# First two items normalised on VectorE, item 0 scored into two bank pairs, fewer fillers

## The chip, the cores and the metric

The kernel runs on all eight cores of one Trainium2 chip. Each core does the whole computation for its own part of the batch, with no exchange between cores. The metric is the device time of the slowest core, in microseconds (us).

## The reference, cut to what matters

Two decoder layers on x of shape (32, 64, 128) and a context of the same shape. Self-attention and cross-attention have 16 heads of 8 numbers, and the scores are over the 64 tokens of a batch row:

```python
x = x + _L0_attn_ref(_layernorm(x, axis=-1), L0_attn_w_qkv, L0_attn_b_qkv, L0_attn_ln_gamma, L0_attn_ln_beta)
x = x + _L0_xattn_ref(_layernorm(x, axis=-1), ctx_1024, ctx_1024, L0_xattn_w_q, ...)
x = x + _L0_ffn_ref(_layernorm(x, axis=-1), L0_ffn_gate_w, ...)       # 8 experts, 2 chosen, and a shared one
x = x + _L1_attn_ref(_layernorm(x, axis=-1), L1_attn_Wkqv, ...)       # causal
x = x + _L1_xattn_ref(_layernorm(x, axis=-1), ctx_1024, ctx_1024, L1_xattn_Wq, ...)
x = x + _L1_ffn_ref(_layernorm(x, axis=-1), L1_ffn_w1, ...)           # quantised, with a convolution
```

The change touches the start of the first of these: layer norm, projections to queries and keys, scores, and their row maxima.

## The kernel before, in words

**Items.** The first two blocks are computed for all 32 batch rows. Two tiles of 128 tokens make a pair of tiles, and there are 8 pairs. An item is one pair in one block: items 0 to 7 are self-attention, items 8 to 15 cross-attention. What follows the 16 items (experts and the whole second layer) works on the core's own pair of tiles.

**The pipeline.** The items go through a software pipeline written out by hand: each engine runs a loop over steps `i` from -3 to 17 (`pipe_pe`, `pipe_act`, `pipe_dve`, `pipe_pool`), and in step `i` it does one stage of several items. Every engine works strictly in the order of its list, and semaphores tie the lists together. Below, TensorE is PE, VectorE is DVE, ScalarE is ACT, GpSimd is POOL; the queue that starts the loads is SP.

**One item's way.** In order:

- Statistics on DVE (`in_stats`, `in_mv`), step k-3.
- The factors on POOL: `in_vareps`, then the power for `in_rstd`, then `in_negmean` and `in_shift`.
- The normalised tokens `xn` on ACT (L1601, an activation with scale and bias).
- A transpose on PE into `psK` (L1788), copied by ACT to `xT`.
- The projections on PE (L345, `pipe_project`), copied by ACT to `kT` and `qT` (L2016, L2017).
- The head masks: `kx` on POOL (L2086; for item 0 on DVE, L2091) and `qx` on POOL (L2097). Each spreads 128x256 to 128x1024 by multiplying with a mask, so that each matmul sees one head of a group.
- The "natural" scores on PE into the two banks `psS` (L1829), half by half: the second half has to wait until DVE has taken the row maxima of the first half from the same banks (L1650).
- The maxima transposed on PE (L1880, `pipe_max_transpose`, one for each item), then the transposed scores less the maxima into `psT` (L1846, L1838), the exponential on ACT (L2024) and the product with the values on PE (L1893).

**The order around the change.** In POOL's step `i` stand: key mask of item i+1, query mask of item i, factors of item i+3, the bias sum `plusbias` of item i+2. In ACT's: exponential of i-2 (second half), `xT` of i+2, exponential of i-1 (first half), `xn` of i+3, `kT` and `qT` of i+2, values of i.

**Fillers.** `keep_clock(pe, n)` (L338) issues n bf16 matmuls on a tile of ones whose result nobody reads. They stand at the start (26), before the transposes of item 1 (4), before the projections of items 0 and 1 (5 each), and in steps 0 and 1 between the halves of the scores (8 each).

## Time and profile before

| | |
|---|---|
| time, median of 3 runs | 228.13 us (225.61 to 228.21) |
| the profiled execution's own time | 228.39 us |
| span of its slowest core (core 1) | 226.6 us |
| what lies around the span | 1.79 us |
| busy: PE, DVE, ACT, POOL | 93%, 67%, 59%, 54% |
| spans of the eight cores | 222.7 to 226.6 us |

The span runs from the first to the last instruction of a core. The granted clock is the share of full speed that TensorE got: 1.00 is 2.4 GHz and 0.50 is 1.2 GHz. All other times below are counted from the start of a core's span. A busy share is an average over stages with different limits; which wait ends last is read in the stage itself.

### The profile page before, as it was taken

The numbers are of one execution on the slowest core, as the hardware profiler recorded it, in microseconds if no ns is written. First come the engines' busy times: TensorE is split into PE (matmuls) and PEld (weight loads), VectorE is DVE, ScalarE is ACT, GpSimd is POOL, SyncE is SP. The second block draws the span as 40 slices with busy tenths as digits, with TensorE's granted clock in tenths as the row PEclk, the third lists the DMA queues.
The fourth block names the chain that finished last, engine by engine and source line by source line (L and its number), as shares of the span: only waits on it lengthen the run. The fifth ranks groups of instructions, "written<-read, shape, count | busy, mean of one in ns | idle before, by whom it ended". The sixth has DMA issues, their size and how long they took to land.

```text
span 226.6 us, 8299 instructions; the slowest of 8 cores (222.7 to 226.6 us)
## 1 busy us (share of the span) xinstructions
PE 210.6 (93%) x3468; PEld 150.0 (66%) x3468; DVE 151.1 (67%) x415; ACT 132.8 (59%) x259; POOL 122.2 (54%) x169
## 2 busy tenths in 40 slices
PE   8697989999999999999999999999999898888895
PEld 5454666666676777776777667598677666657653
DVE  4546744988888988868667737785788138754633
ACT  2545655777566887776567546475468227672052
POOL 8588876888888887996564110341740066320100
PEclk9999967999999999999999999999999999999999
DMA  4435354453342000000000000000000000000000
GB/s 94 166 135 166 118 171 105 141 160 104 90 147 61 4 3 3 3 4 3 3 3 6 3 3 3 0 3 0 3 3 3 3 0 0 3 0 3 0 0 23
DMA packets 3636, 9.86 MB, mean 43 GB/s; under 512 B 400, under 2 KB 1296, under 8 KB 3600
## 3 DMA queue, kind: packets, MB, share of 16 engines
q1 hardware_dynamic: 3600, 9.34, 13.7%
q8 instruction: 27, 0.44, 0.8%
q14 instruction: 9, 0.07, 0.1%
HBM read 9.21 MB, written 0.13 MB: 41 GB/s over the span
## 4 chain that ended last, share of the span: by engine, by line
PE 64%; DVE 15%; POOL 6%; ACT 6%; issue 5%; DMA 2%; SPq 0%; POOLq 0%; ACTq 0%; DVEq 0%
PE psO L1893 12%; PE psS L1829 8%; PE psT L1838 6%; PE psK L345 6%; PE psV L1816 3%; PE psS L345 3%; DMA x<-x_tiles 2%; PE psK L338 2%; PE psQ L345 2%; DVE maxes L1650 2%; PE psV L1921 2%; PE psO L452 2%; PE psK L1788 1%; POOL kx L2086 1%; PE psT L345 1%
## 5 line engine op out<-in xcount | busy, mean ns | idle before, releaser
L1650 DVE TENSOR_REDUCE maxes<-psS 128x16 f32<-128x1024 f32 x32 | 39.0, 1218 | 16.1 <-PE psS L1829 15.9
L1829 PE MATMUL psS<-kx,qT 32*64 32x256 f32 x512 | 35.6, 390 | 0.6 <-DVE maxes L1650 0.5
L2086 POOL TENSOR_TENSOR kx<-kT,w_A 128x1024 f32<-128x1024 f32 x15 | 28.4, 1893 | 14.2 <-ACT kT L2016 14.1
L1838 PE MATMUL psT<-qx,kT 32*64 32x256 f32 x512 | 34.3, 381 | 0.0
L2097 POOL TENSOR_TENSOR qx<-qT,w_A 128x1024 f32<-128x1024 f32 x16 | 30.3, 1893 | 2.5 <-PE psT L1838 2.5
L2024 ACT ACTIVATE shifted<-psT 128x1024 f32<-128x1024 f32 x16 | 16.4, 1022 | 14.0 <-PE psT L1838 14.0
L2024 ACT ACTIVATE probs<-psT 128x1024 f32<-128x1024 f32 x16 | 16.4, 1023 | 10.9 <-PE psT L1838 10.8
L1838 PEld LDWEIGHTS psT<-qx,kT 32*64 32x64 f32 x512 | 20.2, 134 | 3.4 <-issue 0.2
L1829 PEld LDWEIGHTS psS<-kx,qT 32*64 32x64 f32 x512 | 16.4, 132 | 7.2 <-issue 4.9
L1893 PEld LDWEIGHTS psO<-vbd,probs 128*64 128x64 f32 x512 | 17.0, 143 | 5.9 <-issue 5.9
L1601 ACT ACTIVATE xn<-x,in_shift,in_rstd 128x128 f32<-128x128 f32 x32 | 14.0, 485 | 9.8 <-POOL in_shift L1594 9.7
L1893 PEld LDWEIGHTS psO<-vbd,shifted 128*64 128x64 f32 x512 | 16.2, 138 | 5.2 <-issue 4.9
L1893 PE MATMUL psO<-vbd,probs 128*64 128x18 f32 x512 | 18.6, 216 | 0.0
L338 PE MATMUL psK<-ones 128*128 128x256 bf16 x124 | 16.1, 273 | 2.7 <-DVE esums L807 1.7
L1893 PE MATMUL psO<-vbd,shifted 128*64 128x18 f32 x512 | 17.8, 212 | 0.1
L318 POOL TENSOR_TENSOR rstd<-vareps,minus_half 128x2 f32<-128x2 f32 x3 | 2.1, 697 | 27.9 <-DVE vareps L312 27.9
L338 PE MATMUL psO<-ones 128*128 128x256 bf16 x91 | 14.5, 308 | 1.0 <-POOL plus_round L2175 1.0
L338 PEld LDWEIGHTS psK<-ones 128*128 128x128 bf16 x124 | 11.4, 99 | 5.2 <-DVE esums L807 2.2
L1846 PE MATMUL psT<-maxT,maxsel 32*64 32x512 bf16 x128 | 13.3, 403 | 0.6 <-ACT probs L2024 0.6
L2035 ACT ACTIVATE vbd<-psV 64x256 f32<-64x256 f32 x32 | 12.6, 395 | 2.0 <-PE psV L1816 1.6
L1670 DVE TENSOR_TENSOR maxT<-psQ,w_A 128x512 bf16<-128x512 bf16 x16 | 11.0, 685 | 3.4 <-PE psQ L1880 3.3
L1584 POOL TENSOR_SCALAR c_vareps<-c_mv 128x2 f32<-128x2 f32 x8 | 1.7, 214 | 21.3 <-DVE c_mv L1576 21.3
(357 smaller groups left out, 465.3 us busy)
## 6 DMA issues: line engine op xcount, KB each, us to landing
w_D<-weights_D SPq DMA_DIRECT2D x4, 477.5 KB, 3.6
w_F<-weights_F SPq DMA_DIRECT2D x3, 512.0 KB, 3.7
context<-ctx_T SPq DMA_DIRECT2D x2, 512.0 KB, 3.6
w_D<-weights_D SPq DMA_DIRECT2D x2, 477.0 KB, 4.5
w_C<-weights_C SPq DMA_DIRECT2D x2, 418.5 KB, 3.3
x<-x_tiles SPq DMA_DIRECT2D x1, 640.0 KB, 6.8
w_C<-weights_C SPq DMA_DIRECT2D x1, 419.0 KB, 3.3
x<-x_tiles SPq DMA_DIRECT2D x3, 128.0 KB, 5.4
```

Of the source, the lines that this page charges most:

```text
L338: nc.tensor.matmul(bank[:, 0:2 * P], halves[:, 0:P], halves, start=True, stop=True)
L345: last = nc.tensor.matmul(to[r, :], stationary[:, r], moving, start=start, stop=stop)
L1601: nc.scalar.activation(b.xn[:, a, :], src(a), ACT.Identity, bias=b.shift[:, a, :], scale=b.rstd[:, a, :]).then_inc(n.normed.sem, 1)
L1650: nc.vector.tensor_reduce(maxes[:, k % 2, 2 * half:2 * half + 2, 0:2 * HG], psSS[:, :].rearrange("p (g r m) -> p g r m", g=2, m=S), AX.X, ...
L1829: last = nc.tensor.matmul(psS[g % 2][o:o + 64, (b // 2) * 256:(b // 2) * 256 + 256], qT4[rows_of(g), k % 4, batch(b)], kx2[rows_of(g), k % ...
L1838: last = nc.tensor.matmul(psT[g % 2][64 * e:64 * e + 64, n * 256:n * 256 + 256], kT4[rows_of(g), k % 4, batch(b)], qx2[rows_of(g), k % 2, ...
L1846: nc.tensor.matmul(psT[g % 2][64 * e:64 * e + 64, :], maxsel[rows_of(g), e, :], maxT[rows_of(g), k % 2, :, :, :].rearrange("p n h q -> p ( ...
L1893: last = nc.tensor.matmul(psO[64 * n:64 * n + 64, head * 2 * VW:(head + 1) * 2 * VW], ring[:, g, n * 256 + h * S:n * 256 + h * S + S], vbd ...
L2024: nc.scalar.activation(probsTring[k % 2][:, 2 * half:2 * half + 2, :].rearrange("p g n -> p (g n)"), psTT[:, :], ACT.Exp, scale=DH ** -0.5 ...
L2035: nc.scalar.activation(vbd3[r, k % 3, :, :, e, 0:DH], psV[r, 0:2 * D].rearrange("p (t h d) -> p t h d", t=2, d=DH), ACT.Copy).then_inc(t.v ...
L2086: nc.gpsimd.tensor_tensor(kx2[:, k % 2, :, :], bc(kT4[:, k % 4, :], 1, HG), bc(w("headmask"), 2, TOK), ALU.mult).then_inc(t.kx.sem, 1)
L2097: nc.gpsimd.tensor_tensor(qx2[:, k % 2, :, :], bc(qT4[:, k % 4, :], 1, HG), bc(w("headmask"), 2, TOK), ALU.mult).then_inc(t.qx.sem, 1)
```

## The change: what it does

The diff, cut to its core. `EARLY = 2` is the number of items whose `xn` is made on DVE.

```diff
+EARLY = 2
         def pipe_factors(pool, k):
-            pipe_norm_factors(pool, norm_in, k, inorm[k % 2], inorm[k % 2].rstd[:], k - 1, twice=not second(k))
+            b = inorm[k % 2]
+            wait(pool, norm_in.normed, 2 * (k - 1))
+            pipe_power(pool, norm_in, k, b, b.rstd[:], not second(k))
+            if k >= EARLY:
+                nc.gpsimd.tensor_tensor(b.negmean[:], b.mv[:, :, 0:1], minus_one[:], ALU.mult).then_inc(norm_in.rstd.sem, 1)
+                pool.wait_ge(norm_in.rstd.sem, norm_in.rstd.at(k + 1 + shifts_until(k + 1)))
+                nc.gpsimd.tensor_tensor(b.shift[:], b.negmean[:], b.rstd[:], ALU.mult).then_inc(norm_in.shift.sem, 1)
+        def early_apply(dve, k):
+            b, tokens = inorm[k], tile_of(x, k)
+            dve.wait_ge(norm_in.rstd.sem, norm_in.rstd.at(k + 1))
+            for a in range(2):
+                nc.vector.tensor_scalar(b.xn[:, a, :], tokens(a), b.mv[:, a, 0:1], b.rstd[:, a, :],
+                                        ALU.subtract, ALU.mult).then_inc(norm_in.normed.sem, 1)
...
         def pipe_max(dve, k, half):
-            nc.vector.tensor_reduce(maxes[...], psSS[:, :].rearrange(...), AX.X, ALU.max)
+            scores = psTT if k == 0 and half == 1 else psSS
+            nc.vector.tensor_reduce(maxes[...], scores[:, :].rearrange(...), AX.X, ALU.max)
         def pipe_dve(dve, i):
-            if i == STEPS[0] + 3:
-                dve_constants(dve)
...
             if i == 0:
                 first_key_mask(dve)
+                first_query_mask(dve)
             if there(i):
                 pipe_max(dve, i, 0)
             if there(i + 3):
                 pipe_stats(dve, i + 3)
+            if i == -3:
+                early_apply(dve, 0)
+            if i == -1:
+                early_apply(dve, 1)
+                dve_constants(dve)
         def pipe_tokens(pe, k):
             if k == 1:
-                keep_clock(pe, 4, psO)
+                keep_clock(pe, 6, psO)
         def pipe_project(pe, k):
-            if k < 2:
+            if k == 0:
                 keep_clock(pe, 5, psO)
...
+                bank = psT if k == 0 and g >= 2 else psS
...
-                wait(pe, t.rowmax, 2 * i + half)
+                if i > 0:
+                    wait(pe, t.rowmax, 2 * i + half)
         def pipe_pe(pe, i):
             pipe_block(pe, i, 0)
+            if i == 0:
+                pipe_project(pe, 1)
...
-            if there(i + 2):
+            if there(i + 2) and i != 0:
                 pipe_tokens(pe, i + 2)
...
-            if 0 <= i < 2:
-                keep_clock(pe, 8, psO)
+            if i == 1:
+                pipe_value_projection(pe, 1)
             pipe_block(pe, i, 1)
+            if i == 0:
+                pipe_tokens(pe, 2)
+                pipe_value_projection(pe, 0)
...
-            if there(i + 2):
+            if there(i + 2) and i != -1:
                 pipe_project(pe, i + 2)
...
         def pipe_act(act, i):
-            if there(i + 3):
+            if there(i + 3) and i + 3 >= EARLY:
                 pipe_apply(act, i + 3)
         def pipe_pool(pool, i):
-            if there(i):
+            if there(i) and i > 0:
                 pipe_query_mask(pool, i)
             if there(i + 3):
                 pipe_factors(pool, i + 3)
-            if there(i + 2):
-                pipe_plusbias(pool, i + 2)
+            if there(i):
+                pipe_plusbias(pool, i)
...
             sp.dma_start(x[:, 4:6, :]...).then_inc(load.third.sem, 16)
+            sp.wait_ge(load.second.sem, load.second.at(16))
             sp.dma_start(x[:, 6:TILES, :]...).then_inc(load.x.sem, 16)
```

`first_query_mask` is the query mask of item 0 on DVE, with the same operands as POOL's. The line numbers of the changed kernel are 1 to 43 higher.

TensorE, from the second group of fillers to the first scores of item 1. Before:

```order
L338 MATMUL psO<-ones 128x256 x4
L1788 MATMUL psK<-w_A,xn 128x128 x2
L338 MATMUL psO<-ones 128x256 x5
L345 MATMUL psK<-xT,w_A 64x256 x4
L1829 MATMUL psS<-kx,qT 64x256 x8
L1788 MATMUL psK<-w_A,xn 128x128 x2
L338 MATMUL psO<-ones 128x256 x8
L1829 MATMUL psS<-kx,qT 64x256 x8
L345 MATMUL psK<-xT,w_A 64x256 x4
L1816 MATMUL psV<-w_A,xT 128x128 x2
L1880 MATMUL psQ<-identb,maxes 128x128
L1829 MATMUL psS<-kx,qT 64x256 x8
```

And in the changed kernel (L1818 transposes tokens, L346 projects to queries and keys, L1860 scores, L1846 projects to values, L1912 transposes the maxima):

```order
L339 MATMUL psO<-ones 128x256 x6
L1818 MATMUL psK<-w_A,xn 128x128 x2
L1860 MATMUL psS<-kx,qT 64x256 x8
L346 MATMUL psK<-xT,w_A 64x256 x4
L1860 MATMUL psT<-kx,qT 64x256 x8
L1818 MATMUL psK<-w_A,xn 128x128 x2
L1846 MATMUL psV<-w_A,xT 128x128 x2
L346 MATMUL psK<-xT,w_A 64x256 x4
L1912 MATMUL psQ<-identb,maxes 128x128
L1860 MATMUL psS<-kx,qT 64x256 x8
```

The first scores stand ahead of the projection of item 1, the second half goes to `psT` and follows that projection, and the fillers after the transposes are gone (5 and 8 here, 8 more in step 1).

GpSimd, from the factors of item 2 to the start of step 1. Before:

```order
L1582 TENSOR_SCALAR in_vareps<-in_mv 128x2
L1586 TENSOR_TENSOR in_rstd<-in_vareps,minus_half 128x2
L1592 TENSOR_TENSOR in_negmean<-in_mv,minus_one 128x2
L1594 TENSOR_TENSOR in_shift<-in_negmean,in_rstd 128x2
L2107 TENSOR_TENSOR x<-x,w_A 128x256
L2086 TENSOR_TENSOR kx<-kT,w_A 128x1024
L2097 TENSOR_TENSOR qx<-qT,w_A 128x1024
L1582 TENSOR_SCALAR in_vareps<-in_mv 128x2
```

And in the changed kernel:

```order
L1583 TENSOR_SCALAR in_vareps<-in_mv 128x2
L1587 TENSOR_TENSOR in_rstd<-in_vareps,minus_half 128x2
L1626 TENSOR_TENSOR in_negmean<-in_mv,minus_one 128x2
L1628 TENSOR_TENSOR in_shift<-in_negmean,in_rstd 128x2
L2122 TENSOR_TENSOR kx<-kT,w_A 128x1024
L1583 TENSOR_SCALAR in_vareps<-in_mv 128x2
```

The factors of item 3 follow the key mask of item 1 directly: the query mask of item 0 is on DVE, and the bias sum stands two steps later.

VectorE, from the statistics of item 2 to the first maxima, in the changed kernel:

```order
L1571 BN_STATS in_stats<-x 128x6 x2
L1575 MEMSET carrier 128x1
L1577 BN_AGGR in_mv<-in_stats 128x2 x2
L1645 TENSOR_SCALAR xn<-x,in_mv,in_rstd 128x128 x2
L1762 CAST identb<-w_A 128x128
L1763 CAST maxsel<-w_A 128x128
L2127 TENSOR_TENSOR kx<-kT,w_A 128x1024
L2132 TENSOR_TENSOR qx<-qT,w_A 128x1024
L1676 TENSOR_REDUCE maxes<-psS 128x2x8
```

Of these rows, L1645 and L2132 are new on this engine; the others stood in the same order before.

## Rows read from the trace of the kernel before

**Rows 1.** Spans of the cores, with the mean granted TensorE clock.

```profile
core 0: 226.4 us, clock 0.985
core 1: 226.6 us, clock 0.985
core 2: 222.7 us, clock 1.000
core 3: 223.9 us, clock 1.000
...
core 7: 225.5 us, clock 0.983
```

**Rows 2.** Busy time by stretch on cores 0, 2, 5, 7; PEclk before the DMA share.

```profile
28.90:35.60 6.70, 6.70 (x72) 4.51 (x69) 3.38 (x6) 2.79 (x6) 3.71 (x7) 0.50 0.41 114
...
28.90:35.60 6.70, 6.70 (x156) 4.78 (x160) 5.21 (x13) 4.74 (x10) 5.78 (x8) 1.00 0.41 135
...
20.60:24.00 3.40, 3.40 (x34) 2.25 (x42) 0.83 (x6) 1.02 (x3) 3.32 (x3) 0.50 0.55 154
...
13.10:19.90 6.80, 6.80 (x46) 3.45 (x46) 1.86 (x6) 2.19 (x5) 5.02 (x5) 0.50 0.38 92
```

**Rows 3.** TensorE in order of time: cores 0 (two), 2, 7 (two), 1 (two).

```profile
28.75 0.60 PE L1846 MATMUL psT<-maxT,maxsel 32*64 32x512 bf16 x4 [0.62 <-ACT probs L2024]
...
35.62 0.25 PE L1880 MATMUL psQ<-identb,maxes 128*128 128x128 bf16 x1
...
32.47 0.22 PE L1880 MATMUL psQ<-identb,maxes 128*128 128x128 bf16 x1
...
11.77 0.44 PE L1788 MATMUL psK<-w_A,xn 128*128 128x128 f32 x2 [2.33 <-ACT xn L1601]
...
14.61 1.98 PE L1829 MATMUL psS<-kx,qT 32*64 32x256 f32 x16
...
11.70 1.08 PE L345 MATMUL psK<-xT,w_A 128*64 128x256 f32 x8
12.71 1.09 PE L1829 MATMUL psS<-kx,qT 32*64 32x256 f32 x16
```

**Rows 4.** Chain of waits of core 1: start, us, engine and line.

```profile
1.63 5.37 DMA x<-x_tiles
...
13.66 1.89 POOL kx L2086
...
17.49 0.20 POOL in_vareps L1582
...
24.09 0.20 POOL in_vareps L1582
```

**Rows 5.** VectorE of core 1 in order of time.

```profile
8.35 0.49 DVE L1570 BATCH_NORM_STATS2 in_stats<-x 128x6 f32<-128x128 f32 x2 [0.56 <-DMA x<-x_tiles]
...
9.53 1.51 DVE L2091 TENSOR_TENSOR kx<-kT,w_A 128x1024 f32<-128x1024 f32 x1 [0.16 <-ACT kT L2016]
```

**Rows 6.** VectorE and GpSimd in order of time: core 2 (two), core 0 (three).

```profile
9.54 1.23 DVE L2091 TENSOR_TENSOR kx<-kT,w_A 128x1024 f32<-128x1024 f32 x1 [0.44 <-ACT kT L2016]
...
9.96 0.86 POOL L1592 TENSOR_TENSOR in_negmean<-in_mv,minus_one 128x2 f32<-128x2 f32 x1
...
6.96 0.49 DVE L1570 BATCH_NORM_STATS2 in_stats<-x 128x6 f32<-128x128 f32 x2
...
13.39 1.89 POOL L2086 TENSOR_TENSOR kx<-kT,w_A 128x1024 f32<-128x1024 f32 x1 [1.58 <-ACT kT L2016]
...
17.21 0.19 POOL L1582 TENSOR_SCALAR in_vareps<-in_mv 128x2 f32<-128x2 f32 x1
```

**Rows 7.** Groups of VectorE instructions by line and form, busy and mean ns.

```profile
L1650 DVE TENSOR_REDUCE maxes<-psS 128x16 f32<-128x1024 f32 x32 | 39.0, 1218 | 16.1 <-PE psS L1829 15.9
...
L325 DVE TENSOR_SCALAR xn<-x,mv,rstd 128x128 f32<-128x128 f32 x4 | 1.2, 344 | 1.8 <-POOL rstd L318 1.8
```

**Rows 8.** DMA issues: KB each, us from issue to landing.

```profile
x<-x_tiles SPq DMA_DIRECT2D x1, 640.0 KB, 6.8
```

More of the change, by code:

```diff
@@ L1612, in pipe_stats, with shifts_until @@
                 dve.wait_ge(load.x.sem, load.x.at(16))
-            pipe_norm_stats(dve, norm_in, k, tile_of(x, k % PAIRS), inorm[k % 2], norm_in.shift, k - 1)
+            pipe_norm_stats(dve, norm_in, k, tile_of(x, k % PAIRS), inorm[k % 2], norm_in.shift, shifts_until(k - 1))
+        def shifts_until(k):
+            return max(0, k - EARLY)
         def pipe_factors(pool, k):
-            pipe_norm_factors(pool, norm_in, k, inorm[k % 2], inorm[k % 2].rstd[:], k - 1, twice=not second(k))
-        def pipe_apply(act, k):
-            pipe_norm_apply(act, norm_in, k, tile_of(x, k % PAIRS), inorm[k % 2], k - 1)
+            b = inorm[k % 2]
[5 more added lines that the diff above has]
+                nc.gpsimd.tensor_tensor(b.shift[:], b.negmean[:], b.rstd[:], ALU.mult).then_inc(norm_in.shift.sem, 1)
+        def pipe_apply(act, k):
+            b, tokens = inorm[k % 2], tile_of(x, k % PAIRS)
+            act.wait_ge(norm_in.shift.sem, norm_in.shift.at(shifts_until(k + 1)))
+            wait(act, norm_in.normed, 2 * EARLY if k == EARLY else 0)
+            wait(act, norm_in.xT_ps, k - 1)
+            for a in range(2):
+                nc.scalar.activation(b.xn[:, a, :], tokens(a), ACT.Identity, bias=b.shift[:, a, :],
+                                     scale=b.rstd[:, a, :]).then_inc(norm_in.normed.sem, 1)
+        def early_apply(dve, k):
+            b, tokens = inorm[k], tile_of(x, k)
+            dve.wait_ge(norm_in.rstd.sem, norm_in.rstd.at(k + 1))
+            for a in range(2):
+                nc.vector.tensor_scalar(b.xn[:, a, :], tokens(a), b.mv[:, a, 0:1], b.rstd[:, a, :],
+                                        ALU.subtract, ALU.mult).then_inc(norm_in.normed.sem, 1)
         def pipe_route_stats(dve, k):
@@ L1649, in pipe_max @@
             wait(dve, t.parts, 2 * (k - 1))
-            nc.vector.tensor_reduce(maxes[:, k % 2, 2 * half:2 * half + 2, 0:2 * HG], psSS[:, :].rearrange("p (g r m) -> p g r m", g=2, m=S),
+            scores = psTT if k == 0 and half == 1 else psSS
+            nc.vector.tensor_reduce(maxes[:, k % 2, 2 * half:2 * half + 2, 0:2 * HG], scores[:, :].rearrange("p (g r m) -> p g r m", g=2, m=S),
                                     AX.X, ALU.max).then_inc(t.rowmax.sem, 1)
@@ L1828, in natural_scores @@
                 o = 64 * (b % 2)
-                last = nc.tensor.matmul(psS[g % 2][o:o + 64, (b // 2) * 256:(b // 2) * 256 + 256], qT4[rows_of(g), k % 4, batch(b)],
+                bank = psT if k == 0 and g >= 2 else psS
+                last = nc.tensor.matmul(bank[g % 2][o:o + 64, (b // 2) * 256:(b // 2) * 256 + 256], qT4[rows_of(g), k % 4, batch(b)],
                                         kx2[rows_of(g), k % 2, :, batch(b)], start=True, stop=True)
@@ L1988, in pipe_pe @@
                 gate_pe(pe)
-            if there(i + 2):
+            if there(i + 2) and i != -1:
                 pipe_project(pe, i + 2)
             if there(i):
-                pipe_value_projection(pe, i)
+                if i > 1:
+                    pipe_value_projection(pe, i)
                 if i == 7:
@@ L2064, in pipe_act @@
                 pipe_exp(act, i - 1, 0)
-            if i == -2:
-                pipe_qk(act, 0)
-            if there(i + 3):
+            if there(i + 3) and i + 3 >= EARLY:
                 pipe_apply(act, i + 3)
-            if there(i + 2) and i != -2:
+            if there(i + 2):
                 pipe_qk(act, i + 2)
```

4 lines of the change are left out of this document (added).

## The prediction

> **What bounds the kernel now.** I read the spans of the cores first, because the time is that of the slowest. The schedule is the same on all eight, yet core 2 needs 222.7 us and core 1 226.6 [rows 1]. The granted clock says why. From 28.9 to 35.6 core 2 has 1.00 and gets 156 matmul records done, core 0 has 0.50 and gets 72 [rows 2]: the two levels are 2.4 and 1.2 GHz. Just before, TensorE of core 0 sat idle for 0.62 us behind ScalarE's exponential [rows 3]. The fall costs what the transposed maxima of item 2 show: 35.62 on core 0, 32.47 on core 2 [rows 3], 3.15 us, and the spans differ by 3.7. It is the same on core 1 (clock 0.985). Other cores fall elsewhere. Core 7 waits 2.33 us for the tokens of item 1 and then has 0.50 from 13.1 to 19.9; its scores take 1.98 us against 1.09 [rows 2, 3]. Core 5 has 0.50 from 20.6 to 24.0 [rows 2]. So the slowest core is one that fell late, at about 29 us, where TensorE has no slack.
>
> Next, the chain of waits of core 1 up to there. It isn't TensorE: it is GpSimd's key mask of item 1 at 13.66, its query mask of item 0 behind it, then the factors of item 3 at 17.49 and those of item 4 at 24.09 [rows 4]. From one to the other is 6.60 us, a loop of GpSimd and ScalarE (factors, `xn`, `kT`, key mask, query mask). Whatever makes the factors of item 3 earlier moves all behind it, as long as TensorE and VectorE deliver. The change works on the start of that loop, and removes fillers.
>
> **The change part by part.**
>
> *Query mask of item 0 to VectorE.* On GpSimd it stands between the key mask of item 1 (ends at 13.66 + 1.89 = 15.55) and the factors at 17.49 [rows 4]. Its 1.94 us leave the loop once. It now costs VectorE one mask, 1.23 us alone [rows 6] or up to 1.51 beside GpSimd [rows 5]; the first maxima wait for it, and behind them the statistics of item 3, which the factors need.
>
> *Items 0 and 1 normalised on VectorE.* The two activations become four `tensor_scalar`, 1.2 us for four by the nearest row [rows 7], so 0.6 an item. Item 0 gains what GpSimd's two products took, but that isn't what arrives last. VectorE must do the statistics of item 2 before it normalises item 1, and these wait for a load: 8.35 on core 1, with the mask at 9.53 after a wait of 0.16 for `kT` [rows 5]. Statistics and constants thus took 9.53 - 0.16 - 8.35 = 1.02. With 0.6 more and 0.1 for handing over, the key mask of item 0 starts at 10.07, half a us later than now.
>
> *Item 0 scored ahead of the projection of item 1.* Core 1 projects item 1 from 11.70 and scores from 12.71 [rows 3]. Now the scores start when the mask is done, 10.07 + 1.25 = 11.32, and the projection behind them. From the mask's start to the factors of item 3: mask 1.25, scores 1.09, projection 1.08 [rows 3], its copy to `kT` and the handing over 0.61 (from 11.70 + 1.08 to core 0's 13.39 [rows 3, 6]), GpSimd's key mask 1.89, and 0.09 = 6.01. So the factors start at 16.08 instead of 17.49: **1.4 us earlier** on core 1. On core 0 the load is there by 6.96 [rows 6], so that `kT` of item 0 sets the mask: 9.53 if it comes no earlier than now, 8.6 by the load alone. The factors come at 15.5 to 14.6 instead of 17.21 [rows 6], 1.7 to 2.6 earlier. I take 1.6, near core 1's: cores whose load is late tend to be the last.
>
> *Scores of heads 8 to 15 of item 0 in the other banks.* They no longer wait for the first maxima. VectorE then does two masks, the first maxima (1.22 [rows 7]), the statistics of item 3 and the second maxima in a row, from 10.07: masks until 12.57, maxima until 13.8, statistics (0.7) until 14.5. GpSimd's key mask ends at 16.0, so the statistics are in time by 1.5 us. The end of the second maxima, about 15.8, gains as much as the loop.
>
> *The load of x held back.* The load of 640 KB waits for the second pair, which lands at 1.63 + 5.37 = 7.0 [rows 4]. At the 6.8 us that it takes now [rows 8] it lands by 13.8, when VectorE comes to its statistics: 0 at best, 0.1 lost at worst. The loads ahead of it can land earlier, since it no longer shares the way: 0 to 0.9 for the mask (8.35 becomes 7.5). I take 0. The later weights start 1.5 us or more later and still have tens of us.
>
> *Two masks back to back beside GpSimd.* While VectorE runs its mask at 9.54, GpSimd's product of 128x2 needs 0.86 us [rows 6], ending as the mask does. Now the factors of item 2 fall beside two masks, 2.5 us. ScalarE makes `xn` of item 2 ahead of `kT` of item 1, which is on the loop. If GpSimd gets nothing done until 12.57, its last products are out at 12.9, `xn` 0.9 later at 13.8, and `kT` 0.3 later than in my sum: 0 to 0.5, and I take 0. The Trainium skill, GPSIMD Engine Reference, section Key points, has GpSimd sharing its SBUF interfaces with VectorE instructions that have two SBUF inputs; by that the whole 0.5 would be due.
>
> *Fillers.* 5 and 8 leave item 0 and 8 leave step 1, two are added. Their own time was under waits. In step 1 the projection to values takes their place, and it waits for ScalarE's copies of item 0's values, so that place stays about as late as now. What they cost is the clock, below. The bias sum moved by two steps is under GpSimd's slack in steps 0 and 1 and changes nothing after.
>
> **Sum.** 228.39 (own time) = 226.6 + 1.79. Minus 1.6: 226.8. Against the median of the runs, 228.13, it is **226.5**. The late fall remains, since step 2 is the same and its 0.62 us wait with it.
>
> **Rivals.**
>
> *No core falls late.* Of eight cores two did; the run at 225.61 is what a run without it looks like, and core 3 (223.9, clock 1.00 [rows 1]) would give 225.7. With 1.6 off: 224.1. For it: the fall is a matter of where the wait lies, which shifts. Against: three of the four times known are at 228.
>
> *The early gap takes the gain.* TensorE ends its fillers at about 9, and until the scores at 11.3 has only a transpose, as core 7 did before it fell. Its fall costs 1.6 against core 3, whose clock is 1.00 and which is the nearest otherwise (225.5 - 223.9 [rows 1]). A core that falls early and late ends where it does now: 228.0. The Trainium skill, TensorE: Matmul & The Clock Gate, Part 1, says "the default state is throttled, and activity releases the throttle": by that rule the fillers taken away are missed in just this gap, and 228.0 is its result.
>
> *Slower.* The same, but the low clock stays: core 7 had 13 fillers in its 6.8 us at 0.50, and now there are none. If it stays for a second such stretch, through the block of item 1, another 1.6 at least up to the late fall's 3.7 comes on top, less overlap: 226.6 - 1.6 + 1.6 + 1.6 = 228.2, plus 1.79 = 230.0. It decides from the point where a core is at 0.50 beyond about 20 us and falls late too.
>
> *The masks hold GpSimd up* by their full 0.5 and more, and the loop starts only 0.6 earlier: 227.5.
>
> **How the numbers follow.** The forecast 0.42, no late fall 0.18, early gap 0.25, slower 0.10, masks 0.05. Time: 226.5. The range must reach both 224.1 and 228.0 with their own spread: 223.7 to 229.1 leaves out half of the slower case and the low end of the one without a fall, together less than 2 in 10. The forecast's own range is 225.3 to 227.6. Two per cent, about what a measurement of this kernel can tell from no change, are 4.6 us: faster than 223.6 takes no late fall and core 0's gain on all cores, 0.09; slower than 232.7 the worst of the slower case, 0.02; else 0.89.
>
> **What would show it.** The factors of item 3 on core 1 or its like at about 16.1, and 6.60 apart from the next; GpSimd's product beside the masks of item 0, long or short; the first scores at 11.3, ahead of the projection; the maxima of item 2 at about 31 on cores with clock 1.00; the spans of such cores at 221.1. I am wrong if cores with clock 1.00 gain nothing (then the loop isn't the bound), or if more than two or three cores are below 1.00 and for longer than 6.8 us (then the fillers were worth more than the order).

## The result

The changed kernel takes **226.06 us** (median of 20 runs, 224.28 to 227.11), the kernel before 228.16 in the same session (median of 20). The ratio is 0.9926, 95% interval 0.9899 to 0.9953. That is 1.7 us faster by the ratio and 2.1 by the medians: clear of the noise, and far below 2%. The forecast was 226.5, its range 223.7 to 229.1.

The time hides more than it says. These are core executions by their mean granted clock, 160 of after in this comparison and 112 of before (14 runs beside the first experiments), with the median span of each group; 0.985 is counted under 0.98. The 14 are the fast ones of 22 (over all 22, 96 of 176 cores are at 1.00 with 222.7 and 47 at 0.98 with 226.3), while of every other version, here and below, all runs are counted but the few above 235 us, in which one die ran at a far lower clock throughout.

| clock | before: cores, span | after: cores, span |
|---|---|---|
| 1.00 | 65, 222.7 | 24, 220.8 |
| 0.99 | 24, 223.1 | 95, 221.0 |
| 0.98 | 23, 226.2 | 23, 222.4 |
| 0.97 | none | 13, 224.0 |
| 0.96 | none | 5, 225.2 |

A core that nothing slows down gained 1.9 us (222.7 to 220.8). But only 24 of 160 cores are such, where 65 of 112 were, and the slowest core, which sets the time, in most runs still loses 3 to 4 us to a low clock: before by a late fall, now, as its clock suggests, by an early one.

### The profile after

Spans and clocks of the profiled execution, whose own time is 224.39; they answer to [rows 1]:

```profile
core 0: 220.7 us, clock 0.992
core 1: 222.3 us, clock 0.985
core 2: 220.5 us, clock 0.992
core 3: 222.6 us, clock 0.992
...
core 7: 221.2 us, clock 0.992
```

Every core has fallen once, and none late. Busy time by stretch on core 1 (two rows) and core 0 (one), the granted clock (PEclk) standing before the DMA share; they answer to [rows 2]:

```profile
12.00:18.80 6.80, 6.80 (x42) 3.58 (x38) 3.54 (x10) 3.07 (x7) 3.94 (x7) 0.50 0.42 128
28.90:35.60 6.70, 6.70 (x166) 4.77 (x154) 5.29 (x13) 4.82 (x9) 5.78 (x8) 1.00 0.50 146
...
20.20:23.60 3.40, 3.40 (x44) 1.45 (x28) 1.61 (x3) 1.24 (x2) 3.15 (x6) 0.50 0.50 154
```

Cores 1, 4 and 6 have 0.50 (1.2 GHz) from about 12 us for 6.8 us, an early fall; cores 0, 2, 3, 5 and 7 have it from 19 to 20 us for 3.4, a mid fall. The stretch in which core 0 got 72 matmul records done before [rows 2] now has 166 on core 1, at 1.00. TensorE of core 1 in order of time shows what stood ahead of the early fall:

```profile
9.46 0.44 PE L1818 MATMUL psK<-w_A,xn 128*128 128x128 f32 x2 [0.43 <-DVE xn L1645]
10.99 1.09 PE L1860 MATMUL psS<-kx,qT 32*64 32x256 f32 x16 [1.09 <-DVE kx L2127]
12.02 1.98 PE L346 MATMUL psK<-xT,w_A 128*64 128x256 f32 x8
13.92 1.98 PE L1860 MATMUL psT<-kx,qT 32*64 32x256 f32 x16
```

Between the token transposes of item 1 (`L1818`), which now come as soon as VectorE has normalised, and the first scores (`L1860`), which wait for VectorE's key mask, TensorE has nothing for 1.09 us, after 0.43 ahead of the transposes. Then the projection takes 1.98 instead of the 1.08 of [rows 3]. That gap isn't the same on all cores. Ahead of the first scores cores 1, 4, 6, 3 and 7 wait 0.99 to 1.09 us, and the first three of them fell; cores 0, 2 and 5, whose scores come at 10.25 to 10.64, wait 0.46 to 0.55, and none fell there.

Core 3 waited 1.07 and did not fall. On TensorE it has the same projection in 1.08, and its wait of 1.43 ahead of the token transposes of item 3, where the mid fall starts; the last row is the transposed maxima of item 2, which answers to the 35.62 and 32.47 of [rows 3]:

```profile
12.09 1.08 PE L346 MATMUL psK<-xT,w_A 128*64 128x256 f32 x8
13.11 1.09 PE L1860 MATMUL psT<-kx,qT 32*64 32x256 f32 x16
...
18.98 0.41 PE L1818 MATMUL psK<-w_A,xn 128*128 128x128 f32 x2 [1.43 <-ACT qT L2055]
...
31.53 0.22 PE L1912 MATMUL psQ<-identb,maxes 128*128 128x128 bf16 x1
```

VectorE and GpSimd of core 3, which answer to [rows 5, 6]:

```profile
9.79 1.23 DVE L2127 TENSOR_TENSOR kx<-kT,w_A 128x1024 f32<-128x1024 f32 x1
10.93 1.22 DVE L2132 TENSOR_TENSOR qx<-qT,w_A 128x1024 f32<-128x1024 f32 x1
12.23 1.23 DVE L1676 TENSOR_REDUCE maxes<-psS 128x16 f32<-128x1024 f32 x1
...
9.86 1.21 POOL L1626 TENSOR_TENSOR in_negmean<-in_mv,minus_one 128x2 f32<-128x2 f32 x1
11.14 1.06 POOL L1628 TENSOR_TENSOR in_shift<-in_negmean,in_rstd 128x2 f32<-128x2 f32 x1
13.77 1.89 POOL L2122 TENSOR_TENSOR kx<-kT,w_A 128x1024 f32<-128x1024 f32 x1 [1.57 <-ACT kT L2054]
15.75 0.24 POOL L1583 TENSOR_SCALAR in_vareps<-in_mv 128x2 f32<-128x2 f32 x1
```

GpSimd's key mask of item 1 is followed directly by the factors of item 3 (`L1583`); the query mask is gone from between them. These factors start at 14.9 to 16.9 on the eight cores, median 15.7, where they started at 17.2 to 19.1, median 17.4.

### The profile page after: what moved, and what is told of

It is laid out like the page before. It is cut to its first block, busy times and chain, and to the rows that moved or that the text cites. A ratio compares the mean times of both kernels' runs of the same rounds, so it can differ in the third digit from the quotient of the medians.

```text
span 222.6 us, 8256 instructions; the slowest of 8 cores (220.5 to 222.6 us)
## 1 busy us (share of the span) xinstructions
PE 206.7 (93%) x3449; PEld 147.5 (66%) x3449; DVE 153.6 (69%) x420; ACT 131.2 (59%) x255; POOL 120.6 (54%) x164
## 3 DMA queue, kind: packets, MB, share of 16 engines
q1 hardware_dynamic: 3600, 9.34, 14.9%
## 4 chain that ended last, share of the span: by engine, by line
PE 73%; DVE 15%; ACT 5%; issue 4%; POOL 2%; ACTq 0%; DVEq 0%; POOLq 0%
PE psO L1925 13%; PE psS L1860 10%; PE psK L346 7%; PE psT L1869 7%; PE psV L1846 4%; PE psO L339 3%; PE psS L346 3%; DVE maxes L1676 3%; PE psQ L346 3%; PE psK L339 2%; PE psK L1818 2%; PE psV L1953 2%; PE psT L346 2%; PE psO L453 2%; PE psS L608 1%
## 5 line engine op out<-in xcount | busy, mean ns | idle before, releaser
L1676 DVE TENSOR_REDUCE maxes<-psS 128x16 f32<-128x1024 f32 x31 | 37.8, 1218 | 12.4 <-PE psS L1860 12.1
L1860 PE MATMUL psS<-kx,qT 32*64 32x256 f32 x496 | 34.8, 395 | 1.6 <-DVE kx L2127 1.1
L2139 POOL TENSOR_TENSOR qx<-qT,w_A 128x1024 f32<-128x1024 f32 x15 | 28.4, 1893 | 2.1 <-PE psT L1869 2.1
L1860 PEld LDWEIGHTS psS<-kx,qT 32*64 32x64 f32 x496 | 16.2, 133 | 7.4 <-issue 3.9
L1925 PEld LDWEIGHTS psO<-vbd,probs 128*64 128x64 f32 x512 | 16.2, 138 | 5.5 <-issue 5.5
L1925 PE MATMUL psO<-vbd,probs 128*64 128x18 f32 x512 | 17.8, 212 | 0.0
L1637 ACT ACTIVATE xn<-x,in_shift,in_rstd 128x128 f32<-128x128 f32 x28 | 12.2, 484 | 4.7 <-POOL in_shift L1628 4.6
L339 PEld LDWEIGHTS psK<-ones 128*128 128x128 bf16 x124 | 11.4, 99 | 5.3 <-DVE esums L808 2.2
L339 PE MATMUL psO<-ones 128*128 128x256 bf16 x72 | 12.2, 323 | 1.0 <-POOL plus_round L2218 1.0
L1585 POOL TENSOR_SCALAR c_vareps<-c_mv 128x2 f32<-128x2 f32 x8 | 1.7, 215 | 19.9 <-DVE c_mv L1577 19.9
```

Of the source, the lines that this page charges most:

```text
L339: nc.tensor.matmul(bank[:, 0:2 * P], halves[:, 0:P], halves, start=True, stop=True)
L1637: nc.scalar.activation(b.xn[:, a, :], tokens(a), ACT.Identity, bias=b.shift[:, a, :], scale=b.rstd[:, a, :]).then_inc(norm_in.normed.sem, 1)
L1676: nc.vector.tensor_reduce(maxes[:, k % 2, 2 * half:2 * half + 2, 0:2 * HG], scores[:, :].rearrange("p (g r m) -> p g r m", g=2, m=S), AX.X ...
L1860: last = nc.tensor.matmul(bank[g % 2][o:o + 64, (b // 2) * 256:(b // 2) * 256 + 256], qT4[rows_of(g), k % 4, batch(b)], kx2[rows_of(g), k ...
L1925: last = nc.tensor.matmul(psO[64 * n:64 * n + 64, head * 2 * VW:(head + 1) * 2 * VW], ring[:, g, n * 256 + h * S:n * 256 + h * S + S], vbd ...
L2139: nc.gpsimd.tensor_tensor(qx2[:, k % 2, :, :], bc(qT4[:, k % 4, :], 1, HG), bc(w("headmask"), 2, TOK), ALU.mult).then_inc(t.qx.sem, 1)
```

## The experiments

Each was run with the kernel before beside it. "Cores" counts core executions, by clock as in the table above. The kernel before had a median of 228.38 beside the first four, 228.31 beside the next four and 228.30 beside the last three; its cores at 1.00 had 222.7 each time.

### The query mask alone

```
             if i == 0:
                 first_key_mask(dve)
+                first_query_mask(dve)
...
-            if there(i):
+            if there(i) and i > 0:
                 pipe_query_mask(pool, i)
```

> The kernel before with one part of the change alone: the query mask of item 0 on VectorE, behind its key mask, instead of on GpSimd. Theory (the loop of GpSimd and ScalarE starts with the factors of item 3): these come at about 15.6 instead of 17.2 to 17.5, the maxima of item 2 follow 1.5 to 1.9 us earlier on cores with clock 1.00, and the time falls by 1.5 to 1.9 us, that is by most of what the whole change brings (2.1). Rival (the early scores, the normalising on VectorE or the load bring it): the time moves by less than 0.5 us.

Measured: 225.74 us (median of 6), ratio 0.9879 (0.9849 to 0.991). One part of the change brings as much as the whole, by the median a little more; the intervals of the two ratios overlap. Factors of item 3 are at 16.0 to 16.6, 42 of 48 cores are at 1.00 with 221.5, and one alone is below 0.985. GpSimd of core 0 shows what sets the factors now:

```profile
13.43 1.89 POOL L2087 TENSOR_TENSOR kx<-kT,w_A 128x1024 f32<-128x1024 f32 x1 [0.76 <-ACT kT L2017]
15.98 0.19 POOL L1582 TENSOR_SCALAR in_vareps<-in_mv 128x2 f32<-128x2 f32 x1 [0.66 <-DVE in_mv L1576]
```

GpSimd waits 0.66 for the statistics, which stand on VectorE behind two masks and the first maxima. So cores at 1.00 gain 1.2 us (222.7 to 221.5) of the mask's 1.94. And the late fall is nearly gone with it: the second half's transposed scores of step 2 (`L1847`) follow the scores without the wait of 0.62 that [rows 3] shows on core 0. It is so on all eight cores, none of which had fallen before.

```profile
26.95 0.66 PE L1830 MATMUL psS<-kx,qT 32*64 32x256 f32 x8
27.58 0.41 PE L1847 MATMUL psT<-maxT,maxsel 32*64 32x512 bf16 x4
```

### All of the change but the query mask

```
-                first_query_mask(dve)
...
-            if there(i) and i > 0:
+            if there(i):
                 pipe_query_mask(pool, i)
```

> The changed kernel with the query mask of item 0 back on GpSimd, behind the key mask of item 1, all else changed. Theory: the factors of item 3 come 1.9 us later than in the changed kernel (17.1 to 18.4 instead of 15.2 to 16.6), and the time is at the kernel before's or above, 227.5 to 228.5. Rival: the other parts hold the gain, and the time stays within 0.5 us of 226.1.

Measured: 227.02 (12 runs), ratio 0.9936 (0.9911 to 0.9961), below what was expected; by its ratio it is not told apart from the kernel after (0.9926). What tells them apart is the loop. The factors of item 3 are back at 16.8 to 19.4, median 17.5, where the kernel before has them; cores at 0.99 have 223.4 against 221.0. GpSimd of core 0:

```profile
13.58 1.89 POOL L2121 TENSOR_TENSOR kx<-kT,w_A 128x1024 f32<-128x1024 f32 x1 [2.43 <-ACT kT L2053]
15.43 1.89 POOL L2138 TENSOR_TENSOR qx<-qT,w_A 128x1024 f32<-128x1024 f32 x1
17.41 0.19 POOL L1583 TENSOR_SCALAR in_vareps<-in_mv 128x2 f32<-128x2 f32 x1
```

The loop's gain comes from the query mask: without it the new order, banks, load and normalising leave the factors where they were. No core is at 1.00, and the slowest are at 225.3, as they are in the kernel after (225.2), so that the time moves less than the loop.

### Fillers in step 2 of the kernel before

```
             pipe_block, second half, ahead of the transposed scores:
+            if i == 2 and half == 1:
+                keep_clock(pe, 5, psS[0][:, TOK:2 * TOK])
```

> The kernel before with 5 fillers added in step 2, where TensorE waits 0.62 us for the exponential of item 0; they write columns of a score bank that the next scores overwrite. Theory (the late fall of the clock sets the slowest core): no core falls at about 29 us any more, spans of 226.4 to 226.6 with clock 0.985 go, the slowest core is at 224 to 225.5, and the time falls by 2 to 3 us. Rival (what a core loses is decided before that, or the fall only moves to the next gap): the time stays within 0.7 us of before.

Measured: 227.02 (12 runs), ratio 0.9976 (0.9938 to 1.0014), not told apart from the kernel before. The cores at 0.985 or below are nearly gone (2 of 96, against 23 of 112), but 26 now have 0.99 and 225.0, where the like of before has 223.1; in the profiled execution core 6 has 0.50 from 20.7 to 24.1 and its item 2 maxima at 34.15. So the fall in step 2 is tied to its wait, as the prediction held; filling it alone left the slowest core a mid fall, and made that fall dearer. Core 5 of the kernel before had the same one (0.50 from 20.6 to 24.0 [rows 2]) and its item 2 maxima at 33.03, 1.1 us ahead of the 34.15 of core 6 here. A core that is late from a mid fall has no wait in step 2, and the fillers lie on its path: from the token transposes ahead of them to the products behind them core 6 takes 2.81 us and core 5 of before 1.62. On core 1, which did not fall, the fillers cost nothing (maxima at 32.46, against the 32.47 of [rows 3]).

### The fillers back, around the early waits of the kernel after

```
             if there(i + 2) and i != 0:
+                if i == 1:
+                    keep_clock(pe, 10, psO)
                 pipe_tokens(pe, i + 2)
+                if i == -1:
+                    keep_clock(pe, 10, psO)
```

> The changed kernel with 20 fillers more: 10 behind the transposes of item 1, ahead of the first scores, and 10 in step 1 ahead of the transposes of item 3, both where TensorE waits 1.1 to 1.4 us. Theory (the fillers taken away are what makes the clock fall at 12 and at 20 us on every core): most cores show 1.00 up to 25 us, the spans of the cores gather at 220.5 to 221.5 but for those that fall late (224 to 225), and the time falls by 0 to 1.5 us against the changed kernel. Rival (they only fill a wait and lengthen it): time 0.3 to 1 us above the changed kernel's.

Measured: 225.18 (median of 6), in two groups: 223.15 to 223.54, and three runs at 226.8 to 227.2 in which one core fell late. The ratio, 0.9783 (0.975 to 0.9816), is that of the first group alone; 225.18 over 228.38 is 0.986. 45 of 48 cores are at 1.00 with 221.1. Core 7 of the profiled execution, TensorE and the stretch behind:

```profile
27.80 0.56 PE L1877 MATMUL psT<-maxT,maxsel 32*64 32x512 bf16 x4 [0.59 <-ACT probs L2066]
...
34.62 0.29 PE L1912 MATMUL psQ<-identb,maxes 128*128 128x128 bf16 x1
...
27.90:34.80 6.90, 6.90 (x73) 4.51 (x72) 3.39 (x6) 2.84 (x6) 3.91 (x7) 0.51 0.39 134
```

Without an early or mid fall TensorE is in time for step 2, finds ScalarE's exponential unready again, and can fall there. All eight cores of this execution wait there, 0.53 to 0.64 us, and one fell.

### All waits filled

Both edits above together, in the kernel after.

> The kernel after with the 10 fillers behind the token transposes of item 2 (ahead of the waits for the factors of item 3, as in the experiment with these fillers alone), 10 more behind those of item 1, and 5 in step 2 ahead of the second half's transposed scores, where TensorE waits 0.63 us for ScalarE's exponential. Theory A (every fall of the clock starts at a wait of TensorE, and matmuls that nobody needs inside that wait prevent it): no core falls early and none late, so all cores have 1.00 or nearly so and spans of about 221.1, and the slowest core is no longer one that fell: 223.2 to 223.8 in nearly every run, without the runs at 226.8 to 227.2 that the early fillers alone left. Theory B (the late fall isn't set by that one wait): in some runs a core still falls after 20 us, and the times split in two groups as they did, around 223.3 and 227. Theory C (the late fillers lie on the path, 5 times some 0.1 us): all spans 0.3 to 0.5 longer, about 224.

Measured: 224.66 (5 runs), ratio 0.9822 (0.9798 to 0.9845). 38 of 40 cores at 1.00 with 221.2, none below 0.99, no run above 224.87: no late fall. The slowest core of a run is at 222.4 to 223.1 four times of five; on core 6 of the profiled execution TensorE is 0.06 behind core 5's at its last matmuls and the span 1.8 longer (223.1 against 221.3), so that the rest lies behind them, about where the results are stored. That wasn't followed further.

### The kernel before without the fillers

```
-            if k < 2:
+            if k == 0:
                 keep_clock(pe, 5, psO)
...
-            if 0 <= i < 2:
-                keep_clock(pe, 8, psO)
```

> The kernel before without the 5 fillers ahead of the projection of item 1 and without the 8 each in steps 0 and 1, which are the ones that the change leaves out; everything else stays as it is. Theory A (these fillers held the clock up through the waits of steps 0 and 1, and the change pays for their absence with early falls on nearly all cores): most cores show a granted clock below 1.00 here too, and cores that fall early end 1.5 us or more later than the 222.7 of an undisturbed core, at 224 to 226; the time is 228 to 230, the same or slower than the kernel before. Theory B (the many early falls of the kernel after come from its new order, in which TensorE waits for the two masks): the count of cores at 1.00 stays near the 65 in 112 of the kernel before, and the time at 228.2. Theory C (an early fall spares a core the late one, which costs more): no core falls at 28 us any more, and the time is 1 us or more below the kernel before, about 227, with more cores below 1.00.

Measured: 230.25 (6 runs), ratio 1.0072 (1.0052 to 1.0091). No core of 48 is at 1.00, 24 are at 0.97 or below. Spans, then a stretch of core 3 and two of core 4:

```profile
core 3: 227.0 us, clock 0.962
core 4: 228.1 us, clock 0.978
...
13.20:30.30 17.10, 15.48 (x126) 7.74 (x126) 8.19 (x20) 7.22 (x17) 12.44 (x15) 0.50 0.53 151
...
13.20:28.80 15.60, 12.23 (x192) 7.28 (x184) 10.59 (x26) 8.31 (x19) 13.23 (x15) 1.00 0.44 137
28.80:39.00 10.20, 9.80 (x117) 6.20 (x117) 4.59 (x8) 4.34 (x10) 5.86 (x9) 0.50 0.47 138
```

The first theory holds, and the price is above its range; the third is refuted, for late falls came as well, and lasted 10.2 instead of 6.8 us. The fillers that the change leaves out were worth 1.9 us (230.25 less 228.31; 1.6 by the ratio) to the kernel before.

### Normalising on ScalarE again

```
-EARLY = 2
+EARLY = 0
...
-            if i == -3:
-                early_apply(dve, 0)
...
-                early_apply(dve, 1)
...
         def pipe_act(act, i):
+            if i == -2:
+                pipe_qk(act, 0)
             if there(i + 3) and i + 3 >= EARLY:
                 pipe_apply(act, i + 3)
-            if there(i + 2):
+            if there(i + 2) and i != -2:
                 pipe_qk(act, i + 2)
```

The last lines put ScalarE's order of the kernel before back as well: `kT` and `qT` of item 0 are copied ahead of `xn` of item 1. The change had dropped that exception together with the activation, which the cut diff ahead of the prediction doesn't show.

> The kernel after, but items 0 and 1 are normalised on ScalarE again from GpSimd's factors, as before; the query mask on VectorE, the two bank pairs, the order of TensorE, its fillers and the loads are those of the kernel after. Theory A (the loop's start is bounded by VectorE and by GpSimd's two products beside the masks, and the normalising on VectorE gains little because something else arrives last): factors of item 3 within 0.4 us of the kernel after on its median core, 15.8, or up to 0.5 later, time 226.0 to 226.8. Theory B (the normalising on VectorE is worth what GpSimd's products and ScalarE's queue took, 0.8 us or more): factors of item 3 at 16.6 or later, spans 0.8 longer on all cores, time 226.9 or more.

Measured: **223.82** (5 runs), ratio 0.9796 (0.9774 to 0.9818). Both theories missed: the factors are at 15.7 to 15.8 on all eight cores, as the first had it, but the time is 2.2 us *below* the kernel after. All 32 cores counted are at 0.99 or 1.00, with 221.4 and 221.2. TensorE of core 1:

```profile
10.78 0.44 PE L1815 MATMUL psK<-w_A,xn 128*128 128x128 f32 x2 [0.94 <-ACT xn L1637]
11.15 1.09 PE L1857 MATMUL psS<-kx,qT 32*64 32x256 f32 x16
12.17 1.08 PE L346 MATMUL psK<-xT,w_A 128*64 128x256 f32 x8
```

The first scores start at 11.15, against 10.99 with the early normalising, for they wait for the key mask of item 0, and that starts at 9.71 in either. What the early normalising moves is the token transposes of item 1: from directly ahead of the scores, where they cut TensorE's idle time short, to a place 1.09 us ahead of them. Idle are 0.94 here, 0.43 and 1.09 there. In this version all eight cores have that same 0.94 to 0.95, and none fell early.

### The load of 640 KB set free

```
-            sp.wait_ge(load.second.sem, load.second.at(16))
```

> The kernel after without the wait that holds the load of 640 KB of x until the second pair has landed. Theory A (as predicted, the holding back is worth 0 to 0.9 and was taken as 0): time within 0.3 of the kernel after, 225.8 to 226.4; the statistics of item 2, at 7.02 on core 3 of the kernel after behind a wait for a load, no later. Theory B (the load of 640 KB takes bandwidth from the pair and packs ahead of it): the waits for loads at the statistics of item 2 grow by 0.5 us or more on the cores whose loads come last, the key mask of item 0 comes later there, and the time goes to 226.6 or above.

Measured: 226.52 (7 runs), ratio 0.9914 (0.989 to 0.9938), which is not told apart from the kernel after; it lies between what the two theories expected. The traces say a little more. The load takes 6.9 us again, against 4.3, and core 1 now waits longer for the pair ahead of it:

```profile
x<-x_tiles SPq DMA_DIRECT2D x1, 640.0 KB, 6.9
...
8.37 0.49 DVE L1571 BATCH_NORM_STATS2 in_stats<-x 128x6 f32<-128x128 f32 x2 [1.83 <-DMA x<-x_tiles]
```

The first scores of the eight cores start at 10.75 to 11.99, median 11.3, and with the load held back at 10.25 to 11.11, median 10.9; cores at 0.99 have 221.4 against 221.0. So the holding back is worth about 0.4 by the loop. This profile also caught the long early fall, on cores 1 and 7 (225.4 us at 0.962 and 223.7 at 0.968). Core 1 has 0.50 once more, for 3.4 us from about 137.6:

```profile
11.40:25.10 13.70, 13.70 (x101) 7.44 (x105) 6.92 (x17) 5.24 (x12) 8.85 (x11) 0.50 0.44 136
...
11.50:25.10 13.60, 13.60 (x105) 7.16 (x97) 6.51 (x18) 5.26 (x12) 9.13 (x13) 0.50 0.42 123
```

In 14 of the 20 runs of the kernel after the slowest core has a clock of 0.96 or 0.97: by its clock it is such a one. That is read from the clocks, for the one execution of the kernel after that was profiled has no long fall; with one pair of banks, below, it was caught again (core 4, 11.3 to 25.0, 223.8 us at 0.969).

### The one gap filled

```
                 pipe_tokens(pe, i + 2)
+                if i == -1:
+                    keep_clock(pe, 10, psO)
```

> The kernel after with 10 fillers in one place only: behind the token transposes of item 1, where TensorE has nothing until the first scores of item 0 (1.09 us on core 1, between 9.90 and 10.99). Theory A (the early falls, which start at about 12 us, come from this one gap, and the change made it by normalising item 1 early on VectorE, so that its transposes no longer lie directly ahead of the scores): no core falls at 12 us any more, the mid falls at about 19 to 20 stay, since the wait of 1.43 us ahead of the transposes of item 3 is untouched; nearly all cores at a clock of 0.99 with spans of 221.0 to 221.5, none below 0.98, and the time 223.3 to 224.0, as with the normalising undone (223.82). Theory B (the early falls come from the sum of the waits since the start, or from the fillers left out elsewhere): the cores below 0.985 stay, 30 or more of 160 before and 10 or more of 48 here, and the time is 225 or more.

Measured: **223.86** (7 runs), ratio 0.9831 (0.978 to 0.9881). As the first theory said: 30 cores of 48 at 0.99, 18 at 1.00, none below. Core 1 again:

```profile
9.24 0.41 PE L1818 MATMUL psK<-w_A,xn 128*128 128x128 f32 x2 [0.27 <-ACT qT L2057]
9.48 1.25 PE L339 MATMUL psO<-ones 128*128 128x256 bf16 x10
10.67 1.09 PE L1860 MATMUL psS<-kx,qT 32*64 32x256 f32 x16
11.69 1.08 PE L346 MATMUL psK<-xT,w_A 128*64 128x256 f32 x8
...
18.58 0.41 PE L1818 MATMUL psK<-w_A,xn 128*128 128x128 f32 x2 [1.43 <-ACT qT L2057]
```

The early falls came from this one gap: none in 48 cores, where 40 of 160 have the clock of one in the kernel after. The mid ones stay, with their wait of 1.43, and cost 0.7 us a core (221.6 against 220.9).

### Normalising on ScalarE, with fillers at the mid and the late wait

The edit that puts the normalising back, 10 fillers ahead of the token transposes of item 3, and 5 in step 2 as above.

> The kernel after with items 0 and 1 normalised on ScalarE again, 10 fillers ahead of the token transposes of item 3 (the wait of 1.43 us at which the mid fall starts) and 5 in step 2 ahead of the second half's transposed scores. Theory A (with the normalising undone only the mid falls are left, which cost 0.2 us, and a late one can come once they are gone unless its wait is filled too): all cores at 1.00, spans of 221.1, and a time of 223.3 to 223.8, at most 0.3 below the 223.82 without fillers. Theory B (the mid fall spares these cores a late one, and the late fillers don't hold it): some cores at 0.985 and 225, time 226 to 227 in those runs.

Measured: **223.41** (6 runs, 223.09 to 224.27), ratio 0.9823 (0.9765 to 0.988): the lowest median of all versions, though the intervals of the ratios overlap with the gap filled and with the normalising undone. As its first theory said, 47 of 48 cores are at 1.00, with 221.2. That is also what the early normalising is worth to the loop: where it stands and the waits are filled, 45 of 48 cores are at 1.00 with 221.1.

### One pair of banks

```
-            scores = psTT if k == 0 and half == 1 else psSS
+            scores = psSS
...
-                bank = psT if k == 0 and g >= 2 else psS
+                bank = psS
...
-                if i > 0:
-                    wait(pe, t.rowmax, 2 * i + half)
+                wait(pe, t.rowmax, 2 * i + half)
```

> The kernel after, but the scores of heads 8 to 15 of item 0 go into the same pair of banks as those of heads 0 to 7 and wait for VectorE to have read the first, as before. The change's order stays. Theory A (as in the prediction: the loop gets its factors of item 3 from GpSimd's key mask and not from the maxima, so that the second pair of banks gains nothing at the factors; the second scores were at 13.11 on core 3 and the first maxima end at 13.46): the second scores start 0.35 to 0.5 later, factors of item 3 within 0.3 of the 15.8 of the kernel after, spans within 0.3 on cores of equal clock, and a time of 225.9 to 226.7. Theory B (the second pair is what the loop's gain rests on): factors of item 3 at 16.3 or later on the median core, spans 0.5 or more longer at equal clock, 226.8 or above. TensorE waits 0.4 us more at about 13, so that more early falls are possible in either case; by the prediction's own view they would show as clocks below 0.985.

Measured: 226.43 (12 runs), ratio 0.9931 (0.9902 to 0.9961), not told apart from the kernel after. TensorE and GpSimd of core 3:

```profile
13.34 1.09 PE L1860 MATMUL psS<-kx,qT 32*64 32x256 f32 x16 [0.42 <-DVE maxes L1676]
...
15.49 0.19 POOL L1583 TENSOR_SCALAR in_vareps<-in_mv 128x2 f32<-128x2 f32 x1
```

The second scores wait 0.42 for the first maxima and the factors come no later (median 15.4, cores at 0.99 at 220.6). The second pair brings the loop nothing. But the equal times hide another cause. This core fell late (224.6 us at 0.985, 0.50 from 27.4 to 34.2), and by clock and span it isn't alone: 15 of 96 cores are at 0.985 with 224.4 to 225.1, where 1 of 160 is in the kernel after, and such a core is the slowest in 9 of 12 runs. Only 6 of 96 are at 0.97 or below, against 18 of 160. So with one pair of banks the late fall is what sets the time again, and the long early one is rarer; why the banks decide between them wasn't followed.

## Why the prediction held, and where it did not

**The query mask out of the loop: right.** The factors of item 3 were forecast 1.6 us earlier and came 1.7 earlier by the medians; undisturbed cores were forecast at 221.1 and have 220.8. These 24 are a choice, though, for a core whose scores come early has the short gap and keeps its clock. Where the waits are filled and nearly all cores are undisturbed, they have 221.1. With the mask back the factors are at 17.5 again.

**The working for core 1: right in sum, two terms off.** The key mask was forecast to start at 10.07 and starts at 9.71, since the load came before it held anything up and VectorE waited 0.36 for GpSimd's `in_rstd` instead; from there to the factors 6.01 were forecast, and core 1 takes 16.57 - 9.71 = 6.86, of which 0.90 is the projection at the low clock (1.98 against 1.08). Core 3, at 1.00 there, takes 15.75 - 9.79 = 5.96.

**Normalising on VectorE: the price right, its side effect missed.** Two `tensor_scalar` took 0.60. That it isn't what arrives last was said, and holds: at equal clock the loop has 221.1 with it and 221.2 without. That the transposes of item 1 would part from the scores was seen only as a rival's gap "until the scores at 11.3", and it is what decides the slowest core.

**Scores ahead of the projection, two bank pairs: right** that the banks give nothing to the loop; that they decide whether late falls are common (1 of 160 cores against 15 of 96) was not foreseen. What the rest adds to the mask is small: with the mask alone the statistics of item 3 came 0.66 too late for GpSimd on core 0, and undisturbed cores have 221.5, against 221.1 to 221.2 in the versions with the waits filled. Of these 0.3 to 0.4 us the order has a part, and the load held back perhaps the rest; the order was not run by itself.

**The load held back: taken as 0, about 0.4 gained by the loop,** inside the 0 to 0.9 that was given, though the times don't tell it apart from nothing; the load landed in 4.3 us instead of the 6.8 taken.

**Masks beside GpSimd: 0, as taken.** The products beside the masks took 1.21 and 1.06 us instead of about 0.2, longer than the 0.86 of [rows 6]. `xn` of item 2 started 0.04 after the second (12.24), ended at 13.12, and `kT` of item 1 started at 13.22, when its projection (12.09 + 1.08) was just done: hidden by 0.05. The Trainium skill, GPSIMD Engine Reference, section Key points, says that GpSimd shares its SBUF interfaces with VectorE and contends with those of its instructions that have two SBUF inputs. By that rule, the trace agrees: both products end with the masks they lie beside. The half us that it might have cost was covered.

**The late fall remains: wrong.** This is the step that failed. "Step 2 is the same and its 0.62 us wait with it" doesn't hold: in the profile no core falls after 20.2 us, and of 160 cores one looks as if it had (224.7 us at 0.985; the late one with one pair of banks had 224.6 at 0.985). In the kernel after the wait in step 2 is gone from every core with a mid fall (core 3 has none from 26 to 33 us) and is 0.24 to 0.25 on those with an early one. It is back on cores that have lost nothing before: 0.53 to 0.64 with both early gaps filled, 0.54 to 0.64 with the normalising undone, 0.53 to 0.60 with one pair of banks. So a core that falls early or in the middle comes later to step 2 and has no wait to fall by. The wait alone doesn't settle it either: 3 of 48 cores fell by it with both early gaps filled, 15 of 96 with one pair of banks, and none with the one gap filled, where 18 cores came to it undisturbed. The mask alone removes it from undisturbed cores too.

**The early gap: called a rival at 0.25, and it happened,** but with another price. As told, it costs 1.6, as core 7 had shown, and a core that falls early falls late too. On the profiled execution's cores 1, 4 and 6 the spans are 222.2 to 222.4, 1.5 above undisturbed ones, and nothing follows. What sets the median, as far as the clocks tell, is what the slower rival described and gave 0.10: the low clock stays, as from 11.4 to 25.1 us with the load set free, and costs 3.2 (the cores at 0.97, 224.0 against 220.8). Those at 0.96 lose 4.4 (225.2) and have more of it: the two that were traced in versions of this kernel had 0.50 for 17.1 us in all, 13.7 and 3.4 with the load set free, in one piece with the query mask back. The rival's 230.0 was too high since it laid the late fall on top.

So the number came out at 226.06 for 226.5 partly by luck, through two terms that cancel: the late fall of 3.5 us (226.2 against 222.7) went, and an early one of 3.2 to 4.4 came. By the prediction's own test, "if more than two or three cores are below 1.00 and for longer than 6.8 us (then the fillers were worth more than the order)", it was wrong in one half and not in the other: 136 of 160 are below 1.00, but by their clocks only 20 for longer than 6.8 us, at most two in a run. What the test was to tell holds all the same: filling one gap is worth 2.2 us in this kernel (226.06 against 223.86), as much as the whole change brought, and the fillers that were left out were worth 1.9 to the kernel before. The Trainium skill, TensorE: Matmul & The Clock Gate, Part 1, has it that "the default state is throttled, and activity releases the throttle". By that rule the trace agrees in which way it goes: 24 of 160 cores at 1.00 without the fillers, 45 of 48 with 20 of them in the early gaps. It doesn't agree in the release: on core 1 with the load set free TensorE's records show it busy for 13.70 of 13.70 us, and the clock stayed at 0.50 all the while. The 228.0 that it was credited with rested on a late fall on top, which didn't come.

Open stays why one core falls at a gap and its neighbour with the same gap doesn't (core 3 of the kernel after waited 1.07 before 11.07 and kept 1.00 until 19.9), and why the low clock lasts 6.8 us on one and 13.7 on another. Both are told here as counts. Open too is the 1.4 us by which core 3 (222.6) is above core 7 (221.2) at the same clock; it has 0.3 of it at the maxima of item 2, 0.7 at those of item 3 and 1.2 at those of item 6, without a fall.

## What to carry to other kernels

Work that fills an idle engine has two values: what it computes, and where it lies. Moving an operation earlier than its consumer needs it gains nothing, and here it opened a gap of 1.09 us on TensorE, by which a core could lose 3.2 us and more to the clock; ten idle matmuls in that gap, or leaving the operation where it was, gave back 2.2. A filler is free only where there is a wait: on the core that came late to step 2, five of them cost 1.1. Before a loop of several engines is reordered as a whole, run its parts one by one: one mask on the other engine brought 225.74, the whole package 226.06, and the package less one part 223.82.

Where a program on eight cores is timed by its slowest, ask of each wait not what it costs but what it can set off, and look at all cores: the median core of this change is at 221.2 us, and the time is 226.06.

## What the runs showed of the hardware

- The low clock held while TensorE was busy throughout by its records: 13.70 of 13.70 us at 0.50 on core 1 with the load set free, 6.80 of 6.80 on core 1 of the kernel after.
- A wait of TensorE went ahead of each kind of fall in this pipeline (1.09, 1.43 and 0.62 us), and with matmuls in it that kind was gone or nearly so. The same wait need not bring a fall: of eight cores that waited 0.53 to 0.64 us in step 2, one fell.
- The falls read from the profiles lasted from 3.4 to 17.1 us; in one execution of the kernel after, five cores had one of 3.4 and three one of 6.8.
- Cores at 0.99, the clock of one fall of 3.4 us, are later than undisturbed ones by 0.2 us (221.0 against 220.8, kernel after) up to 2.4 (223.9 against 221.5, query mask alone, where core 7 of the profiled execution had its one fall at 136.4 us and a span of 223.2). That the price depends on how close TensorE is to being the bound there is likely, but was not shown.
- A product of 128x2 on GpSimd takes as long as the VectorE mask beside it has left: 0.19 us alone, 0.86 to 1.21 beside one.
